# Full-array products as column tiles of 64, all steps in another order, and zero-tile products in the tail

## What was changed

Products on the full 128x128 array are issued as two products, each on a column tile of 64: `qk`, `x1`, `off_t`, `tr`, `qk2`, `v2` and `prep`. `et` keeps the full array. `mix`, before on row tiles of 64, is now on 128 rows and column tiles of 64, the lower rows of `at_sb` being zero. `at` and `off_t` are now plain products with the identity rather than transposes. The lists of all engines have another order. A new step `hot` multiplies a zero tile into `xb` at nine places behind the last sampling step; `warm` is placed seven times, as before.

Of the lists the diff below shows the same stretch of TensorE's list, pairs 6 and 7, before and after (lines wrapped), and the end of the new one.

```diff
@@ -51,34 +51,74 @@
 PLAN = {
...
-        s3b.6 wx1.7 s4a.6 sp6.6 s4b.6 qk.8 s5a.6 s5b.6 attn.8 wx2.7 sp7.6 s6a.6 tr0.7 s6b.6 v2.5 s7a.6 sp8.6 logit.5
-        at.8 tr1.7 sp0.7 mix.8 s7b.6 s8a.6 tr2.7 x1.8 s8b.6 sp1.7 off.8 et0.5 wx0.8 sp2.7 et1.5 s0a.7 off_t.8 s0b.7
-        av.5 sp3.7 wx1.8 fuse.4
+        s0b.6 x1.7 s1a.6 ff.3 sp4.6 off.7 s1b.6 ff2.3 off_t.7 sp5.6 wx0.7 s2a.6 v2.5 s2b.6 s3a.6 s3b.6 qk.8 sp6.6 wx1.7
+        attn.8 s4a.6 s4b.6 sp7.6 wx2.7 tr0.7 logit.5 at.8 s5a.6 s5b.6 mix.8 tr1.7 s6a.6 s6b.6 sp8.6 tr2.7 x1.8 s7a.6
+        s7b.6 off.8 sp0.7 et0.5 s8a.6 off_t.8 s8b.6 et1.5 sp1.7 s0a.7 av.5 wx0.8 sp2.7 fuse.4 s0b.7 wx2.8 qk2.6 sp3.7
+        wx1.8 v2.6 s1a.7 sp4.7 logit.6 s1b.7 s2a.7 sp5.7 s2b.7 s3a.7 s3b.7 tr0.8 sp6.7 s4a.7 s4b.7 s5a.7 s5b.7 s6a.7
...
+        qk2.8 hot.1 logit.8 fuse.6 hot.2 hot.3 v2.8 hot.4 et0.8 gate.7 et1.8 av.8 scan.7 hot.5 ff.6 fuse.7 gate.8 hot.6
+        scan.8 ff2.6 hot.7 fuse.8 ff.7 hot.8 ff.8 ff2.7 hot.9 ff2.8
+    """,
...
@@ -91,7 +131,8 @@
         "et1": "et_ok1", "av": "x3_ok", "gate": "gate_ok", "scan": "scan_ok", "fuse": "x4_ok", "ff": "ff_act",
         "ff2": "y_out_ok"}
 RING = 6
-WARM = {1: 5, 2: 2, 3: 5, 4: 1, 5: 3, 6: 2, 7: 3, 8: 3, 9: 3, 10: 3, 11: 3, 12: 3}
+HOT = {1: 4, 2: 2, 3: 3, 4: 2, 5: 5, 6: 5, 7: 8, 8: 13, 9: 4}
+WARM = {1: 5, 2: 2, 3: 5, 4: 1, 5: 3, 6: 2, 7: 3}
 XE = 3
 
 
@@ -149,7 +190,7 @@
         a_sum = sb("a_sum", [P, 1])
         a_rec = sb("a_rec", [P, 1])
         a_nrm = sb("a_nrm", [P, C])
-        at_sb = sb("at", [C, P])
+        at_sb = sb("at", [P, P])
         mix = sb("mix", [P, P])
         mix_b = sb("mix_b", [P, 1])
         x1 = sb("x1", [P, PIX])
@@ -311,27 +352,42 @@
             ident = part("ident")
             ident16 = sel_sb[:, 0:P]
 
+            def columns_of(t):
+                return slice(C * t, C * (t + 1))
+
             def prep(n):
                 if n == 1:
                     pe.wait_ge(par_late, 16)
                     turn(pe, S, "mb", "prep", n)
-                    nc.tensor.matmul(mb[:, 0:P], part("v_w"), part("p_w"), start=True, stop=True)
-                    nc.tensor.matmul(mb[:, P:P + 1], part("p_w"), col("v_b"), start=True, stop=True)\
-                        .then_inc(prep_mm, 1)
+                    for t in range(2):
+                        nc.tensor.matmul(mb[columns_of(t), 0:P], part("v_w")[:, columns_of(t)], part("p_w"),
+                                         start=True, stop=True)
+                    for t in range(2):
+                        mm = nc.tensor.matmul(mb[columns_of(t), P:P + 1], part("p_w")[:, columns_of(t)], col("v_b"),
+                                              start=True, stop=True)
+                    mm.then_inc(prep_mm, 1)
 
             def warm(n):
                 once(pe, n, 1, idle_ok, 1)
                 for _ in range(WARM[n]):
                     for t in range(2):
-                        nc.tensor.matmul(yb[0][C * t:C * (t + 1), :], idle[:, C * t:C * (t + 1)], idle[:, :], start=True, stop=True)
+                        nc.tensor.matmul(yb[0][columns_of(t), :], idle[:, columns_of(t)], idle[:, :], start=True, stop=True)
+
+            def hot(n):
+                once(pe, n, 1, ev("xe_ok"), PAIRS * TAPS)
+                for _ in range(HOT[n]):
+                    for t in range(2):
+                        nc.tensor.matmul(xb[C * t:C * (t + 1), :], idle[:, C * t:C * (t + 1)], idle[:, :], start=True, stop=True)
 
             def qk(n):
                 once(pe, n, 1, par_first, 16)
                 pe.wait_ge(x_loaded[n % 2], 16 * ((n + 1) // 2))
                 turn(pe, S, "mb", "qk", n)
                 for h in range(HALVES):
-                    mm = nc.tensor.matmul(mb[:, 2 * P * h:2 * P * (h + 1)], x_in[n % 2][:, P * h:P * (h + 1)],
-                                          part("qk_w"), start=True, stop=True)
+                    for t in range(2):
+                        mm = nc.tensor.matmul(mb[columns_of(t), 2 * P * h:2 * P * (h + 1)],
+                                              x_in[n % 2][:, P * h + C * t:P * h + C * (t + 1)],
+                                              part("qk_w"), start=True, stop=True)
                 mm.then_inc(ev("qk_mm"), 1)
 
             def attn(n):
@@ -347,22 +403,29 @@
                 once(pe, n, 1, par_first, 32)
                 pe.wait_ge(ev("a_nrm_ok"), n)
                 turn(pe, S, "mb", "at", n)
-                nc.tensor.transpose(mb[0:C, 0:P], a_nrm[:, :], ident).then_inc(ev("at_mm"), 1)
+                nc.tensor.matmul(mb[0:C, 0:P], a_nrm[:, :], ident, start=True, stop=True).then_inc(ev("at_mm"), 1)
 
             def mix_step(n):
                 once(pe, n, 1, par_in, 16)
+                once(pe, n, 1, zero_ok, 6)
                 pe.wait_ge(ev("at_ok"), n)
                 turn(pe, S, "mb", "mix", n)
                 a, b = AT["av_w"]
-                nc.tensor.matmul(mb[:, 0:P], par_sb[0:C, a:b - 1], at_sb[:, :], start=True, stop=True)
-                nc.tensor.matmul(mb[:, P:P + 1], at_sb[:, :], par_sb[0:C, b - 1:b], start=True, stop=True)\
-                    .then_inc(ev("mix_mm"), 1)
+                for t in range(2):
+                    nc.tensor.matmul(mb[columns_of(t), 0:P], par_sb[:, a + C * t:a + C * (t + 1)], at_sb[:, :],
+                                     start=True, stop=True)
+                for t in range(2):
+                    mm = nc.tensor.matmul(mb[columns_of(t), P:P + 1], at_sb[:, columns_of(t)], par_sb[:, b - 1:b],
+                                          start=True, stop=True)
+                mm.then_inc(ev("mix_mm"), 1)
 
             def x1_step(n):
                 pe.wait_ge(ev("mix_ok"), n)
                 turn(pe, S, "mb", "x1", n)
-                nc.tensor.matmul(mb[:, 0:PIX], mix[:, :], x_in[n % 2][:, :], start=True, stop=True)\
-                    .then_inc(ev("x1_mm"), 1)
+                for t in range(2):
+                    mm = nc.tensor.matmul(mb[columns_of(t), 0:PIX], mix[:, columns_of(t)], x_in[n % 2][:, :],
+                                          start=True, stop=True)
+                mm.then_inc(ev("x1_mm"), 1)
 
             def off_step(n):
                 pe.wait_ge(ev("x1_pad_ok"), n)
@@ -379,7 +442,9 @@
 
             def off_t(n):
                 pe.wait_ge(ev("off_ok"), n)
-                nc.tensor.transpose(ma[:, 0:P], off[:, :], ident).then_inc(ev("pos_mm"), 1)
+                for t in range(2):
+                    mm = nc.tensor.matmul(ma[columns_of(t), 0:P], off[:, columns_of(t)], ident, start=True, stop=True)
+                mm.then_inc(ev("pos_mm"), 1)
 
             def tr(g0, g1, index):
                 def step(n):
@@ -395,8 +460,10 @@
                         for b in range(2):
                             for h in range(HALVES):
                                 at = 2 * PIX * (g - g0) + PIX * b + P * h
-                                mm = nc.tensor.transpose(bk[:, at:at + P], parts[:, 2 * h + b, 4 * g:4 * g + 4, :, :],
-                                                         ident16)
+                                for t in range(2):
+                                    mm = nc.tensor.transpose(bk[columns_of(t), at:at + P],
+                                                             parts[:, 2 * h + b, 4 * g + 2 * t:4 * g + 2 * (t + 1), :, :],
+                                                             ident16)
                     mm.then_inc(ev(f"tr_mm{index}"), 1)
                 return step
 
@@ -475,9 +542,11 @@
                 once(pe, n, 1, prep_act, 5)
                 once(pe, n, 1, ev("prep_ok"), 1)
                 turn(pe, S, "mb", "qk2", n)
-                nc.tensor.matmul(mb[:, 0:PIX], part("q_w"), x2[n % 3][:, :], start=True, stop=True)
-                nc.tensor.matmul(mb[:, PIX:2 * PIX], part("k_w"), x2[n % 3][:, :], start=True, stop=True)\
-                    .then_inc(ev("qk2_mm"), 1)
+                for j, w in enumerate((part("q_w"), part("k_w"))):
+                    for t in range(2):
+                        mm = nc.tensor.matmul(mb[columns_of(t), PIX * j:PIX * (j + 1)], w[:, columns_of(t)],
+                                              x2[n % 3][:, :], start=True, stop=True)
+                mm.then_inc(ev("qk2_mm"), 1)
 
             def v2_step(n):
                 pe.wait_ge(ev("x2_ok"), n)
@@ -485,8 +554,10 @@
                 once(pe, n, 1, ev("prep_ok"), 1)
                 turn(pe, S, "mb", "v2", n)
                 for h in range(HALVES):
-                    mm = nc.tensor.matmul(mb[:, P * h:P * (h + 1)], x2[n % 3][:, P * h:P * (h + 1)], pv_w[:, :],
-                                          start=True, stop=True)
+                    for t in range(2):
+                        mm = nc.tensor.matmul(mb[columns_of(t), P * h:P * (h + 1)],
+                                              x2[n % 3][:, P * h + C * t:P * h + C * (t + 1)], pv_w[:, :],
+                                              start=True, stop=True)
```

(54 more changed lines are left out.)

26 lines of the change are left out of this document (22 added, 4 removed).

## What the kernel has to compute

```python
def reference(x, ...):                                   # x: 16 x 64 x 16 x 16
    # L0: attention between channels
    q, k, v = wq @ x + bq, wk @ x + bk, wv @ x + bv      # per image, 64 x 256
    x = x + softmax(q @ k.T / sqrt(64)) @ v
    # L1: deformable convolution, 9 taps, then batch norm and relu
    om = conv3x3(x, w_off) + b_off                       # 27 channels: 18 offsets, 9 masks
    py, px = offset_y + row + ky - 1, offset_x + column + kx - 1
    sampled = bilinear(x, py, px) * sigmoid(mask)        # zero outside of the image
    x = relu(bn(einsum('bckhw,ock->bohw', sampled, w_dcn) + b_dcn))
    # L2: attention between pixels
    q, k, v = wq @ x + bq, wk @ x + bk, wv @ x + bv
    x = x + wp @ (softmax(q.T @ k * 64**-0.5) @ v.T).T + bp
    # L3: norm, depthwise 3x3, four gated scans of 5 taps (left, right, down, up), fuse, gated feed-forward
    y = depthwise3x3(ln2d(x, ln1_w, ln1_b)) + dw_b
    o = sum(conv5_along_d(y, dw_w_d) * sigmoid(g_w_d @ y + g_b_d) for d in (lr, rl, tb, bt))
    x = x + fuse_w @ o + fuse_b
    a, g = split(ff1_w @ ln2d(x, ln2_w, ln2_b) + ff1_b)  # 2 x 128 channels
    return x + ff2_w @ (a * sigmoid(g)) + ff2_b
```

## Where the time went without the edit

| | |
|---|---|
| time, median of 3 runs | 318.79 us (318.0 to 320.42) |
| profiled execution | 321.36 us, span 319.5 us |
| mean granted TensorE clock | 0.979 |
| TensorE products (PE) busy | 292.0 us, 91%, 2438 instructions |
| TensorE weight loads (PEld) busy | 176.6 us, 55% |
| VectorE (DVE) busy | 213.2 us, 67% |
| ScalarE (ACT) busy | 192.7 us, 60% |
| GpSimd (POOL) busy | 56.0 us, 18% |

### Its profile

One profiled execution on the slowest core, in us unless ns is written; L12 is line 12 of the kernel. 1 busy time (PEld: TensorE's weight loads), 2 busy tenths in 40 slices (PEclk: granted clock), 3 DMA queues, 4 the chain that ended last, 5 costly groups with the idle time before them and its releaser, 6 DMA issues.

```text
span 319.5 us, 6533 instructions
## 1 busy us (share of the span) xinstructions
PE 292.0 (91%) x2438; PEld 176.6 (55%) x2438; DVE 213.2 (67%) x423; ACT 192.7 (60%) x399; POOL 56.0 (18%) x139
## 2 busy tenths in 40 slices
PE   8869899999999999999999999799999999868734
...
DVE  3163755867889499648976837576899698554431
ACT  2267565766887676667585645567795755565232
...
PEclk9996999999999999999999999999999999999995
...
DMA packets 3054, 4.93 MB, mean 15 GB/s; under 512 B 336, under 2 KB 2768, under 8 KB 2896
## 3 DMA queue, kind: packets, MB, share of 16 engines
...
...
## 4 chain that ended last, share of the span: by engine, by line
PE 74%; DVE 10%; DMA 5%; ACT 4%; issue 3%; POOL 2%; SPq 1%; DVEq 0%; POOLq 0%; ACTq 0%
PE ps_cv L467 20%; PE ps_pair L544 10%; PE ps_yb L427 7%; PE ps_pair L413 5%; PE ps_ma L374 4%; PE ps_ma L398 3%; DMA sb_par<-in_par 3%; PE ps_pair L499 3%; PE ps_mb L509 3%; DVE sb_wt L830 2%; PE ps_pair L564 2%; DVE sb_dw_acc L871 2%; PE ps_mb L520 2%; PE ps_pair L531 2%; PE ps_mb L553 2%
## 5 line engine op out<-in xcount | busy, mean ns | idle before, releaser
L830 DVE TENSOR_TENSOR sb_wt<-ps_yb,sb_xe 128x512 f32<-128x512 f32 x144 | 94.1, 686 | 36.6 <-PE ps_xb L422 35.4
L467 PE MATMUL ps_cv<-sb_wt,sb_w_x 128*64 128x256 f32 x576 | 81.1, 392 | 0.6 <-DVE sb_wt L830 0.5
L669 ACT ACTIVATE sb_xe<-ps_xb 128x512 f32<-128x512 f32 x72 | 42.9, 595 | 14.3 <-PE ps_xb L422 14.2
L467 PEld LDWEIGHTS ps_cv<-sb_wt,sb_w_x 128*64 128x64 f32 x576 | 34.4, 136 | 26.2 <-issue 12.6
L544 PE MATMUL ps_pair<-sb_y_pad,sb_par 64*128 64x256 f32 x320 | 37.5, 383 | 0.4 <-ACT sb_ff_g L752 0.4
L967 POOL TENSOR_TENSOR sb_parts<-sb_hat,sb_parts 128x256 f16<-128x256 f32 (+2 forms) x40 | 24.3, 640 | 75.3 <-ACT sb_parts L639 75.3
L544 PEld LDWEIGHTS ps_pair<-sb_y_pad,sb_par 64*128 64x128 f32 x320 | 30.6, 184 | 6.6 <-issue 2.9
L871 DVE SCALAR_TENSOR_TENSOR sb_dw_acc<-sb_z_pad,sb_par,sb_dw_acc 128x256 f32<-128x256 f32 x56 | 26.2, 507 | 11.6 <-ACT sb_dw_acc L721 7.5
L427 PE MATMUL ps_yb<-sb_hats,sb_sel 32*128 32x512 f16 x144 | 30.2, 388 | 1.6 <-DVE sb_wt L830 1.5
L422 PE MATMUL ps_xb<-sb_hats,sb_sel 32*128 32x512 f16 x72 | 28.1, 391 | 0.1
L974 POOL TENSOR_SCALAR sb_sc<-sb_mv 128x1 f32<-128x1 f32 x16 | 4.3, 270 | 131.2 <-DVE sb_mv L865 75.0
...
## 6 DMA issues: line engine op xcount, KB each, us to landing
...
```

What stands on the lines that cost most here:

```text
L467: mm = nc.tensor.matmul(cv[C * b:C * (b + 1), 0:PIX], w_x[n % 2][:, b, h, k, :], wt_of(n, k, h)[:, PIX * b:PIX * (b + 1)], start=(k == 0 a ...
L669: nc.scalar.activation(xe[t % XE][:, :], xb[:, :], ACT.Copy).then_inc(ev("xe_ok"), 1)
L830: nc.vector.tensor_tensor(wt_of(n, k, h)[:, :], yb[h][:, :], xe[t % XE][:, :], ALU.mult)\
```

## Forecast, written ahead of the run

TensorE was taken to bound most of the span, a chain of waits the last 35 us. 318.8 - 7 - 1 + 1.6 + 1.4 - 1 gave about 313 us; predicted 312.8 us, range 307 to 318.5.

## On the chip

The kernel now needs 4.9% less time.

The changed kernel takes 303.41 us (median of 4 runs, 303.06 to 303.61) against 318.7 us (median of 4, 318.0 to 320.42): ratio 0.951, 95% interval 0.947 to 0.955. In a second comparison it was 303.47 us against 321.45 us, ratio 0.944 (0.936 to 0.951). The span of the profiled execution went from 319.5 to 301.8 us. The profiled execution of before took 321.36 us, 2.7 us over its median, so the spans show 17.7 us where the medians show 15.3. TensorE's granted clock is at half for longer in some executions of a kernel than in others, and the time moves with it, so a mean clock is given where it matters.

What follows compares the result with a forecast made beforehand.

Steps and rivals of the forecast that it cites:

- the main mechanism, fewer changes of the array's shape: TensorE's stream: column tiles cut shape changes from some 32 to 24 per image pair, 0.11 us each, about 7 us gained.
- the step that took TensorE as full from the start to the tail: TensorE, busy 39.53 of 40.00 us from 120 to 160 us, was taken to bound the run until the last 35 us.
- the 3.0 us of costs set against the gain: TensorE's stream: 1.6 us for `at` and `off_t` as products plus 1.4 us for doubled fp16 transposes.
- The gain on the borders: Between TensorE groups of different shape: 0.11 us lost per change, eight fewer per pair, eight pairs, about 7 us gained.
- 1 us on top: Steps that also stand beside row-tiled groups of their own shape may add one us of gain.
- The count: Shape changes counted by eye over about one image pair, sixth to seventh: some 32 to 24, eight fewer per pair.
- 1.4 us for twice as many fp16 transposes: fp16 transposes double, 160 to 320; 0.1 us for 20 or so groups, 1 to 2 us, entered as 1.4 us.
- the way to a slower kernel that it feared most: 64-wide transposes and weight loads run at instruction rate: 0.25 us more per group over 64 groups, 16 us, ending at 325 us.
- 1.6 us for `at` and `off_t` as plain products: `at` and `off_t` become products of two instructions, estimated 0.1 us each, 16 times, 1.6 us lost.
- The tail: Last ff1 group took 1.45 us at lowered clock against 1.14; zero products restore that and the output product, about 1 us.

## Afterwards

### Why the prediction was wrong in size, and what the gain consists of

The forecast was 312.8 us (307 to 318.5); the kernel took 303.41 against 318.7 us, ratio 0.951 (0.947 to 0.955). The direction and the main mechanism, fewer changes of the array's shape, were right. What failed is the step that took TensorE as full from the start to the tail: it left waits and the start at nothing, where the middle gained 2.5 us of waits and the start 4.8 us of the profiled executions. The second miss is the 3.0 us of costs set against the gain, of which at most about 1 us showed.

**Main cause: TensorE's stream in the middle became shorter, because the array changes its shape less often.** Between the sampling of the first pair and the scan of the sixth, the stretch shrank from 223.0 to 212.3 us in the profiled executions, 10.8 us before rounding and more than half of the 17.7 us of span. Of these 10.8 us, 2.5 are waits; with 0.55 us of transposes added that the new order moved into the stretch, the stream itself is 8.8 us shorter for 69 changes of shape less (255 to 186), 0.13 us each. With only the tiles, in the old order, the stretch lost 5.5 us; with only the order, 4.7 us; both 10.8 us. Where both kernels walk the same list, a product of x with the q and k weights plus the sampling group ahead of it took 2.03 us on the full array and 1.74 us as two column tiles between column-tiled neighbours. Ahead of a 32-row tile, 8 transposes of 128 and 16 of 64 both took 0.55 us. Where both neighbours have another shape, so that no change goes, a like product took 1.66 us and 1.67 us with the group ahead of it: nothing gained. Over the stretch, one change less was worth 0.10 us on average (20 groups), two were worth 0.24 us (9 groups). So it isn't the tile that is faster, but the border that is gone. The Trainium skill, "TensorEngine Tiling (Array Packing)", section "Key Properties", says that a change of tiling mode, not of tile, drains TensorE; the traces agree, with 0.10 to 0.13 us per change on average.

**The gain on the borders was read from one side.** The prediction priced a change at 0.11 us, from a sampling group that ends on a full-array group, and counted 64 of them and 1 us on top: 8 us against 8.8 us measured. The count held (69, though it was made by eye over one pair), the price was a little low (0.13, and that is net of the added costs).

**The costs set against it were too large.** The prediction charged 1.4 us for twice as many fp16 transposes; they cost nothing to speak of (0.55 us for a group of eight, 0.55 to 0.58 for sixteen, 0.47 where a column-tiled group follows). So the way to a slower kernel that it feared most, 0.25 us more for each group, did not show. It charged 1.6 us for `at` and `off_t` as plain products, 0.1 us each. That is right for `off_t`: where the number of changes stayed the same, the product took 0.10 us longer in both places, about 0.8 us in eight pairs. `at` lost as much at its borders as it gained in length: from the start of the group ahead to the start of the group behind it moved by -0.22 to +0.12 us in the same list. The Trainium skill, the same page, section "Gotcha 2: Feature Incompatibilities", says that column tiling excludes the transpose mode for float32; no run here split a float32 transpose into column tiles. As a float32 transpose of 64 columns `at` cost a column-tiled neighbour 0.10 to 0.14 us, as a group of another shape does, which fits.

**No term for waits.** The prediction read 39.53 of 40.00 us busy and took TensorE as full everywhere. In the middle it waited 3.7 us in sum, 1.7 of them at 205 us for an input image; the new order leaves 1.1 us, and so does the new order on full-array products. The gain is 2.5 us.

**No term for the start.** The thirteenth sampling step comes at 43.2 instead of 48.5 us; 0.55 of that is the transposes moved behind it, and 4.8 us are real. Both kernels begin the second pair's product with the q and k weights at the same time (15.66 and 15.65 us), so all of it is gained behind that. 2.7 us go with the clock: in the profiled execution of before the granted clock is at half (1.2 of 2.4 GHz) from 26.0 to 32.8 us, behind a stretch in which TensorE was busy 4.57 of 6 us, and the eight steps that cover it, up to the first sampling step, took 8.07 us, where the same steps of the same kernel took 5.40 us at full clock. The other 2.1 us are the order's, mostly waits: TensorE's named waits from that product to the thirteenth sampling step fell from 3.6 to 1.3 us. The half clock stood in the clock row of the page, as a 6 in its fourth slice, and the prediction looked at the tail alone. This clock term belongs to that execution; others of the kernel before took 317.66 to 318.75 us with a mean clock of 0.99, which is likely why the medians differ by 2.4 us less than the spans. With zero products put in those early gaps of the kernel before, the clock stayed up there, but the time was 320.65 against 320.46 us. In the changed kernel, taking out the two filler steps of this stretch changed nothing (303.65 against 303.47 us, clock at full). With the new lists on the full-array products that step already comes at 43.9 us. Thus the order itself is what gained at the start. What exactly keeps the clock up, with 4.60 of 6 us busy against 4.57, stays open.

**The tail was right in kind, half in size.** The forecast was 1 us. Without the zero products the end from the last ff1 group on took 8.7 us, with them 6.5: 2.2 us, ff1 1.56 to 1.16 us and ff2 1.14 to 0.68 us. Without them the new tail as a whole is 0.6 us longer than the old one (48.5 against 47.9 us), so 1.6 us remain. With the new order and the zero products, but on full-array products, the tail took 48.1 us, no less than before, so the tiles have their part in it too.

Sum of the spans: start -5.3, middle -10.8, tail -1.6, together -17.7 us. Tiles alone took 1.3% off the time (0.987) and the order with the zero products 2.6% (0.974); both together 4.9%. The tiles alone made the stream 6.5 us shorter; 1.0 us of it went into longer waits in the old order, and the remaining 5.5 us show in the time where runs of like clock are compared (314.05 and 314.11 against 319.45 and 319.54 us at a mean clock of 0.984 or 0.985). The median gained less, 4.7 us, as other runs of it had a mean clock down to 0.966. What of the order's gain comes from TensorE's list and what from those of the other engines was not measured.
